# Moving fifteen weight sums from the first feed-forward product into the attention

**Profile.** The page is one execution under the profiler, slowest core; times in us unless marked ns, Lnnn a source line. Parts: engine busy times, 40 slices in busy tenths (PEclk is TensorE's granted clock), DMA queues, the critical chain, the costliest instruction groups (busy, mean ns, idle before and its releaser), DMA issues.

```text
span 2169.3 us, 35877 instructions; the slowest of 8 cores (2155.7 to 2169.3 us)
## 1 busy us (share of the span) xinstructions
PE 1887.2 (87%) x11992; PEld 1052.4 (49%) x11992; DVE 1368.8 (63%) x2224; ACT 1078.9 (50%) x1629; POOL 376.5 (17%) x528
## 2 busy tenths in 40 slices
PE   0321889999999999998889999899899999999997
PEld 0220455656666575757444444444355544444443
DVE  3881656555555556566568888888877496646461
ACT  4986326666666675766465556554368700000000
POOL 0100000011010101010003222222111053324150
PEclk9655999999999999999899999999999999999999
DMA  9999446776777776676337777676599687675541
GB/s 307 326 327 329 147 161 230 247 271 247 269 259 251 256 277 247 250 253 237 137 103 248 250 260 275 215 273 223 184 297 298 204 264 250 193 209 203 195 155 39
DMA packets 84980, 507.92 MB, mean 234 GB/s; under 512 B 11968, under 2 KB 12224, under 8 KB 33984
## 3 DMA queue, kind: packets, MB, share of 16 engines
q1 hardware_dynamic: 35712, 252.89, 34.4%
q0 software_dynamic: 44480, 235.96, 31.3%
q10 hardware_dynamic: 4608, 16.78, 2.6%
HBM read 463.63 MB, written 41.94 MB: 233 GB/s over the span
## 4 chain that ended last, share of the span: by engine, by line
PE 68%; DVE 10%; DMA 10%; issue 6%; ACT 4%; DVEq 0%; POOL 0%; SPq 0%; ACTq 0%; POOLq 0%
PE bk L1456 20%; PE bk L1349 10%; PE ac L1275 9%; PE ac L1261 8%; DMA ws<-wa 5%; PE bk L1432 5%; PE ac L1268 4%; PE op L1327 3%; DMA ss<-wa 3%; PE tp L1314 3%; PE sp L1301 2%; PE ac L1349 2%; DVE wi L593 2%; DMA ql<-o_d 1%; DVE zz L812 1%
## 5 line engine op out<-in xcount | busy, mean ns | idle before, releaser
L1456 PE MATMUL bk<-w2q,hqT 128*128 128x512 fp8e4 x2048 | 450.4, 382 | 5.1 <-DVE ao L992 5.1
L1349 PE MATMUL bk<-wr,xf 128*128 128x512 fp8e4 x1792 | 392.9, 382 | 12.2 <-DVE wr L600 12.2
L593 DVE TENSOR_SCALAR wi<-ws,wsc 128x1024 int32<-128x1024 f32 x288 | 251.5, 873 | 127.9 <-PE bk L1456 118.9
L1456 PEld LDWEIGHTS bk<-w2q,hqT 128*128 128x128 bf16 x2048 | 200.4, 98 | 251.6 <-issue 16.5
L1009 ACT ACTIVATE ss<-ss 128x2048 f32<-128x2048 f32 x144 | 274.7, 1909 | 20.6 <-DMA ss<-wa 13.4
L1349 PEld LDWEIGHTS bk<-wr,xf 128*128 128x128 bf16 x1792 | 175.3, 98 | 225.5 <-issue 19.6
L1122 ACT ACTIVATE pr<-sp,nb,qs 128x2048 bf16<-128x2048 f32 (+7 forms) x128 | 167.8, 1311 | 233.9 <-DVE nb L848 233.8
L1275 PE MATMUL ac<-wq,xqT 128*128 128x256 bf16 x2048 | 233.1, 274 | 5.2 <-ACT qT L1071 3.1
L1261 PE MATMUL ac<-xqT,wq 128*128 128x512 bf16 x1024 | 233.6, 384 | 3.3 <-DVE wq L597 3.3
L845 DVE TENSOR_REDUCE mx<-sp 128x1 f32<-128x2048 f32 (+7 forms) x128 | 173.6, 1357 | 69.3 <-PE sp L1302 68.7
L1275 PEld LDWEIGHTS ac<-wq,xqT 128*128 128x128 bf16 x2048 | 198.9, 98 | 29.7 <-issue 5.7
(11 more groups left out here) (154 smaller groups left out, 2258.4 us busy)
## 6 DMA issues: line engine op xcount, KB each, us to landing
ws<-w SPq DMA_DIRECT2D x128, 1024.0 KB, 6.8
ss<-w POOLq DMA_DIRECT2D x110, 1024.0 KB, 7.5
ws<-wa SPq DMA_DIRECT2D x75, 1024.0 KB, 9.1
ss<-wa SPq DMA_DIRECT2D x18, 1024.0 KB, 13.6
sz<-w POOLq DMA_DIRECT2D x18, 1024.0 KB, 8.2
ss<-wp POOLq DMA_DIRECT2D x16, 1024.0 KB, 7.3
h_d<-hr POOLq DMA_DIRECT2D x128, 128.0 KB, 4.7
ws<-wp SPq DMA_DIRECT2D x16, 1024.0 KB, 7.5
```

The costliest lines, as they stand in the source:

```text
L593: v.tensor_scalar(near, ws[stage(n)][:, lo:hi], wsc[:, 4 + col:5 + col], 1.0, ALU.mult, ALU.min).then_inc(v_tern.sem, v_tern.up(("read", n ...
L1349: m = te.matmul(acc[:, :], xf[t][:, cc * P:(cc + 1) * P], wr[f % 2][:, cc * 512:(cc + 1) * 512], start=(cc == 0), stop=(cc == CC - 1))
L1456: m = te.matmul(bk[t][:, :], hqT[q][t][:, (fc % 16) * P:(fc % 16 + 1) * P], w2q[n % 8][:, e * 512:(e + 1) * 512], start=(fc == 0), stop=(f ...
```

**Timings so far.**

- time, median of 3: 2170.58 us
- profiled execution: 2170.79 us
- its span (slowest core): 2169.3 us
- PE / DVE / ACT / POOL busy: 87% / 63% / 50% / 17%
- start of the first and last exp (attention): 313.2 / 1127.7 us
- start of the first and last late sum: 1163.8 / 1481.1 us
- DMA over the span: 234 GB/s

**Computes.**

```
xn = layernorm(x)                          # x: 4 x 2048 x 2048
bitlinear(x, w): xq = round(x * 127/max|x|, per row); wq = round(w / mean|w|) in {-1, 0, 1}
x + attn(xn, w_qkv, w_proj) + ffn(xn, w1, b1, w2, b2)
attn: qkv = bitlinear(xn, w_qkv); 16 heads of 128, causal softmax; bitlinear(out, w_proj)
ffn:  h = gelu(bitlinear(layernorm(xn), w1) + b1)         # 8192 wide
      bitlinear(layernorm(h), w2) + b2
```

**Patch.** NS1 goes from 126 to 141: 141 of the 144 later sums stand in the attention, 140 of them at 1.25 a slot in slots 0 to 111 (before: 125 in 112 slots), and 3 are left behind gelus 22, 27 and 32 (before: 18, behind gelus 22 to 107). With 1.25 a slot, the slots with two sums are those whose number is 3 modulo 4. The stores of the attention's output, which stand between the loads for the sums in one queue, are put at other loads to match.

```diff
-NS1 = 126
+NS1 = 141
 LATE = N1 + NPJ + N2 - NS1
...
                 g.dma_start(out=ss[n % 3][:, :], in_=piece_src(NA + n)).then_inc(ld_sum2.sem(n), 16)
-                if n >= 25 and n % 18 == 7:
-                    store_o((n - 25) // 18)
+                if n >= 27 and n % 20 == 7:
+                    store_o((n - 27) // 20)
```

**Outcome.** Run time went down by 0.55%.

The kernel takes 2159.08 us (median of 4 runs, 2156.47 to 2161.59) against 2170.85 us before (4 runs, 2170.14 to 2172.44): ratio 0.9945, 95% interval 0.9927 to 0.9962. That is 11.8 us less.

What follows compares the result with a forecast made beforehand. It took TensorE as the bound: 97% busy in the attention, its own matmuls in the rest of the stage. 5 us gained in the feed-forward less 1 us lost in the attention gave 2166.5 us, range 2157 to 2176.

Steps and rivals of the forecast that it cites:

- The attention bears the sums: Attention: neither ScalarE (to 73%) nor DMA (to 275 GB/s) binds; between 2 us gained and 4 us lost.
- The expected 1 us of loss: Attention: the likeliest effect of taking in 15 more sums, within 2 us gained to 4 us lost.
- The rival of the prediction: Attention: half of 28 double slots lose 0.8 us, 11 us in all, 2177 us; slower by over 0.2%: 0.18.
- The prediction's reason: Attention: double sums fall in slots with two filler units, TensorE some 3.5 us longer, so exps are seldom held.
- VectorE gets 6 to 12 us back: Feed-forward's first product: of VectorE's 32.6 us waiting for the attention's rows, 6 to 12 us go.
- one of the two ways named for it: Feed-forward: a late sum just ahead of gelu 8f-1 puts off the rows' load issue by up to 2.1 us.
- the other way named: Feed-forward: the loads of the late sums share the DMA with the loads of the attention's rows; no separate size.
- Of TensorE's 12.2 us about 5 should go: Feed-forward's first product: TensorE's 12.2 us of waiting for quantised weights from VectorE shrink by about 5 us.
- The rest of the stage is TensorE's own matmuls, which the change leaves alone: Feed-forward's first product: beyond the waits, TensorE's matmul time was taken as unchanged, so no gain was counted.

**Why the prediction was right in direction and range, and short in size.**

The prediction was 2166.5 us, range 2157 to 2176, with faster by over 0.2% the likeliest; measured were 2159.1 us. It gave the feed-forward 5 us of gain and the attention 1 us of loss; measured were about 12 and 0.

**The main cause.** It lies in one stage, the feed-forward's first product from its unit 16 on (112 of 128 units, 16 matmuls each). Before, 1 MB loads for the late sums shared the DMA there with the eight 512 KB loads of the attention's output for which VectorE waits, and two of them were issued just ahead of such a load, the third and the eighth, in the same queue. VectorE waited 30.5 us for them in all (mean of eight cores), so quantised weights came late, and TensorE stood 10.2 us in a stage that its own matmuls fill. With 15 of the 18 late loads gone, VectorE waits 20.6 us and TensorE stands 2.5 us, and the stage goes from 410.3 to 398.1 us. With the 15 loads alone put back, the stage took 410.5 us; with the 15 sums alone put back on ScalarE, 399.5 us; with all 18 loads and sums kept and only the two colliding loads issued two units earlier, 401.6 us; with all kept and the attention's rows loaded three units earlier, 394.9 us. In the kernel's time the loads alone brought back 8 to 9 of the 11.8 us (ratios 0.9981 and 0.9986 to before, in two trials) and loads and sums together all of it (1.000); the sums' own part is between nothing and 3 us.

**The attention bears the sums: right.** Fifteen sums more, 25 GB/s more of DMA (253 to 278 over 340 to 1010 us) and 28 slots with two sums for 13 cost nothing: 809.3 us on the mean core both times, and TensorE's wait for exps was 8.0 us against 9.5. With loads and sums put back in the feed-forward and the denser attention kept, the time was that of before, ratio 1.000 (0.999 to 1.001). The expected 1 us of loss did not come. The rival of the prediction, that half of the double slots would lose 0.8 us each, did not happen. The prediction's reason, that the double slots are those with two filler units, where TensorE takes longest, fits this, but no run put the double sums elsewhere.

**VectorE gets 6 to 12 us back: right, 9.9 us.** But one of the two ways named for it was wrong. A late sum ahead of the gelu of unit 8f-1 was said to put off the issue of the rows' load by up to 2.1 us. The issue comes 2.32 us after VectorE's evacuation of that unit before and 2.24 us after it now: 0.08 us, eight times, is 0.6 us, and 0.53 of them are the eighth load's, which stood behind the issue of the 1 MB load in GpSimd's queue. The sum that went from just ahead of the gelu of unit 63 changed nothing: the load behind that gelu was issued after 2.24 us both times. The whole of the rest is the other way named, the shared DMA: from issue to use the loads took 6.5 us before and 5.3 us after (means of eight cores), 1.2 us less eight times.

**"Of TensorE's 12.2 us about 5 should go": too small.** On the mean core 7.8 of 10.2 us went. The 12.2 us were six waits of unequal length on one core. The longest, of 4.1 us, stood behind the eighth load; on each other core the longest, of 3.0 to 4.6 us, stood behind the third or the eighth, the two collisions, and they went with them; after, this wait is at most 1.8 us on any core. An even share of the wait for 15 of 18 loads would have said 10.2 x 15/18 = 8.5 us, nearer than the 5 us taken.

**"The rest of the stage is TensorE's own matmuls, which the change leaves alone": wrong, and this term was missing.** The matmuls of the stage, the same in number, took 400.0 us before and 395.6 us after. On the slowest core, after a wait of 4.08 us, 20 matmuls took 308 ns each against 218 ns ahead of it, and the granted clock was 0.94 of 2.4 GHz on the mean of two 30 us windows there, a mixture of its levels of 2.4 and 1.2 GHz; after, it was 1.00. Over the stage its mean on the eight cores went from 0.986 to 0.998, and 400.0 x 0.012 is 5 us, of the size of the 4.4 us measured. So a microsecond of removed wait brought 12.2/7.8 = 1.6 us here. The Trainium skill (TensorE: Matmul & The Clock Gate, "Part 1: The HAM clock gate") describes a gate that takes the array's clock to 1.2 GHz when it has been idle; the fall at the wait of 4.08 us agrees.

**What is left open.** Whether a 1 MB load issued from another engine's queue just ahead of the rows would do the same wasn't tried. So it is shown that the place of the large load decides, and the order in the queue is the likely reason, but the share of the engines that it takes from any queue isn't ruled out. The cost of ScalarE's 15 sums, 1.4 us of the stage, is within what the cores differ among themselves. The stages come from one profiled execution of each kernel.

**What to carry to other kernels.**

A small load that an engine waits for shortly after its issue must not be issued behind a large one that nobody needs soon: issuing the small ones three units earlier, a change of two lines, gave 0.83% here with all the traffic kept, against 0.55% for taking 15 of 18 large loads away (two separate sets of runs, whose intervals touch; the stages, 394.9 and 398.1 us, stand in the same order). When traffic is moved, list where each load falls against the loads that are waited for, instead of spreading it evenly in thought. And price a wait of TensorE above its length where it stands for microseconds at a stretch: the clock behind it is part of the bill.

**What the runs showed of the hardware that was not expected.**

- A 512 KB load took 10.15 us from issue to use with a 1 MB load issued 1.3 us ahead in the same queue, and 4.8 us without. A 1 MB load issued just behind it left VectorE's wait at 2.2 and 3.3 us; moving the large one two units (about 7 us) ahead was enough, the wait falling from 7.0 to 3.0 us.
- TensorE's clock costs came in small doses: on the mean core 7.8 us less of waiting gave back 4.4 us of matmul time as well. In the kernel before, each wait of 3 us or more came with a fall of the granted clock and none under 1.9 us did by itself; with the loads put back alone, one wait of 3.2 us had no fall.
- In the attention DMA at 282 GB/s instead of 257, with its 16 engines 85% busy instead of 73%, slowed nothing that TensorE waited for; in the feed-forward's stage the engines were less busy (0.70 before, 0.63 after) and the traffic did cost. There, where the loads fall mattered more than how many there were.
